# Attention maxima turned, split and moved by halves of the heads: one change to a fused attention and mixture kernel on one Trainium2 core

## The chip, the cores and the metric

The kernel runs on 1 core of one Trainium2 chip. The metric is the device time of one launch in microseconds (us), lower is better. Engines are named as in the profile: PE is TensorE (matmuls and transposes), PEld its weight loads, DVE is VectorE, ACT is ScalarE, POOL is GpSimd, SP is SyncE, which here only issues DMAs. Each engine runs its own instructions in program order, and engines wait for each other through semaphores.

## The reference

Two batches of 1024 rows of 512 numbers go through four layers, each added to its input: a gated attention with 4 heads, a mixture-scaled sign layer, an attention with 32 query heads and one shared key and value head, and the sign layer again. The change lies in the third:

```
qkv = layernorm(x) @ Wqkv                 # q: 32 heads of 16; k, v: one head of 16
scores = einsum('bqhd,bkd->bhqk', q, k) * 0.25 + slope[h] * (k_pos - q_pos)
scores = where(k_pos <= q_pos, scores, -1e30)
probs  = softmax(scores, axis=-1)
x = x + einsum('bhqk,bkd->bqhd', probs, v).reshape(B, S, 512) @ Wo
```

The softmax needs, for each query row and head, the maximum of its scores before the exponentials are taken.

## The kernel before

The 1024 queries of a batch are 8 tiles `qt` of 128 rows (NT = 8). For each tile the scores are made twice. Unit `max` has them with queries on the partitions: PE fills a pair buffer (three of 2 x 512 columns, the ring `pair`), and DVE reduces it to maxima (L1244), one column for each head. There are 152 such units in a batch: 4, 8, 16, 16, 20, 24, 32 and 32 for tiles 0 to 7. For tiles 4 to 7, whose keys need two chunks, DVE joins the two results by a minimum of the negated maxima (L1250). Unit `mt` ("turn" in this text) has PE transpose the 128 x 32 negated maxima of the tile (L1005), DVE split them into a high and a low part (`mT_hi` L1256, `mT_lo` L1258), and SP move both into rows of the stacked queries `qs` by 4 DMAs (L613). Unit `exp` then has the scores with keys on the partitions (L1015), the maximum already subtracted by those rows of `qs`; ACT writes the exponentials into one of six buffers `pb` (L824). Step `pv` multiplies them by the values (L871).

The exponentials are ordered in 72 groups of a batch. A group is (qt, half, kt): one half of the heads against one block of 128 keys, two `exp` units and, two groups later, one `pv` (LAG = 2). `exp qt.half.kt.gp` below names a unit. The maxima of later tiles are spread over the groups, at most 3 in one (MAX_RATE), so that the turn of tile qt is done LEAD = 4 groups before its first exponential; whatever doesn't fit goes ahead of the first exponential, in a list `first`. When a tile's last `pv` is done, `ot` (transpose back, L1031), `tt` (L1036) and `wo` (output projection, L1041) follow one, two and three visits to the values later. `mt`, `ot`, `tt` and `wo` share one buffer (`single`, a ring of one): each waits until DVE or ACT has taken the one before.

The stacked queries of two tiles are put together by a step `stack` of 28 DMAs on SP. Stacks 0 and 1 are made ahead of the maxima; stack 2 is placed in SP's order behind the turn of tile THIRD_BEHIND = 1, stack 3 behind that of tile MOVE_BEHIND = 4. From the 53rd `pv` of a batch on (TAIL_AT) parts of the next layer are put between the groups.

The first exponential of a tile waits on `max_moved[qt % 2]`, which counts the DMAs of the turns.

Of the kernel before, what the change touches and what calls it, by code (L numbers as in the profile page):

```python
# [15 lines left out]
P = 128  # L16
# [8 lines left out]
HEADS = (slice(0, HP), slice(HP, P))  # L25
G = HB // 2
GQ = 4
QR = 32
E = 8
EPS = 1e-5  # L30
# [25 lines left out]
def plan():  # L56
# [72 lines left out]
    for b in range(B):  # L129
# [112 lines left out]
def softmax_events():  # L242

    groups = [(qt, half, kt) for qt in range(NT) for half in range(2) for kt in range(qt + 1)]
    extra = [[] for _ in groups]
    at, room_left = len(groups), 0  # L250
    first = []
    for qt in reversed(range(NT)):
        start = qt * (qt + 1) - LEAD
        if at > start:
            at, room_left = start, MAX_RATE
        us = [("mt", qt)] + [("max", qt, c, g) for c in reversed(range(qt // TPC + 1))
                             for g in reversed(range(0, G, packed(qt, c)))]
        for u in us:
            if room_left == 0:
                at, room_left = at - 1, MAX_RATE  # L260
            (extra[at] if at >= 0 else first).insert(0, ("unit",) + u)
            if u[0] == "max":
                room_left -= 1
    ev = []
    waiting = []
    for n, (qt, half, kt) in enumerate(groups):
        ahead = extra[n]
        waiting.append((qt, half, kt))
        exps = [("unit", "exp", qt, half, kt, gp) for gp in range(2)]
        for what in GROUP_ORDER:  # L270
            if what == "exp":
                ev.append(exps.pop(0))
            elif what == "max" and ahead:
                ev.append(ahead.pop(0))
            elif what == "pv" and len(waiting) > LAG:
                q2, h2, k2 = waiting.pop(0)
                ev.append(("pv", q2, h2, k2))
                ev += after(q2, h2, k2)
        ev += ahead
    for q2, h2, k2 in waiting:  # L280
        ev.append(("pv", q2, h2, k2))
        ev += after(q2, h2, k2)

    return first, put_off(ev)


def after(qt, half, kt):
# [21 lines left out]
def build(nc, x_in, bv_q, bv_k, bv_v, wqkv_in, wo_in, w_in, bias_in, gate_in, ics_in, ocs_in, cq_in, ramp_in, out):  # L309
    units, events = plan()  # L310

    with ExitStack() as ctx:
# [222 lines left out]
        def tile_index(b, f, t):  # L535
            return (2 * b + f) * NT + t

        def last_max(b, qt):
            return unit_of["max", b, qt, qt // TPC, G - packed(qt, qt // TPC)]

        first_max = {}
        for u in units:
# [20 lines left out]
        def _(eng):  # L563
# [30 lines left out]
            for e in events:  # L594
                if e[0] == "stack":
                    move_stack(*e[1:])
                elif e[0] == "store":

                    _, b, t = e
                    eng.wait_ge(xf_added, tile_index(b, 1, t + 1) + 1)  # L600
                    eng.dma_start(ov[b, :, t:t + 2, :], x[:, t:t + 2, :]).then_inc(stored[t // 2], 16)
                    if b + 1 < B:

                        eng.wait_ge(stored[t // 2], 16 * (b + 1))
                        eng.dma_start(x[:, t:t + 2, :], xv[b + 1, :, t:t + 2, :]).then_inc(x_loaded[t // 2], 16)
                elif e[0] == "unit" and e[1]["kind"] == "mt":

                    b, qt = e[1]["args"]
# [219 lines left out]
        def _(eng):  # L828
# [47 lines left out]
            for e in events:  # L876
# [117 lines left out]
                                            after_q[mine, 0:HP].unsqueeze(1).to_broadcast([HP, n, HP]),  # L994
                                            start=False, stop=True, skip_group_check=n > 1)
                elif kind == "mt":
                    _, qt = args
                    if qt == 0:

                        eng.wait_ge(xa_added, HA * NC * (b + 1))  # L1000
                    if qt < TPC:
                        eng.wait_ge(*took_at(last_max(b, qt)))
                    else:
                        eng.wait_ge(max_ready, b * (NT - TPC) + qt - TPC + 1)
                    mm = eng.transpose(bank[0:HB, 0, 0:P], nmx[:, qt % 2, :], ident[:, :])  # L1005
                elif kind == "exp":

                    _, qt, half, kt, gp = args
                    g = (2 * half + gp) * GQ
                    if (half, kt, gp) == (0, 0, 0):  # L1010
                        eng.wait_ge(max_moved[qt % 2], 16 * 4 * ((b * NT + qt) // 2 + 1))
                        if qt == 0:
# [34 lines left out]
        def _(eng):  # L1047
# [96 lines left out]
            for e in events:  # L1144
# [91 lines left out]
                elif kind == "max":  # L1236
                    _, qt, c, g = args
                    w = width(qt, c)
                    o = mx[:, qt % 2, c, :] if qt >= TPC else nmx[:, qt % 2, :]
                    if 2 <= qt < TPC and g == 0:  # L1240
                        eng.wait_ge(filled, unit_of["mt", b, qt - 2]["k"] + 1)
                    n = packed(qt, c)
                    o = o.rearrange("p (j g) -> p j g", j=2)[:, :, g:g + n]
                    eng.tensor_reduce(o, bank[:, :, 0:n * w].rearrange("p j (a w) -> p j a w", a=n), AX.X, ALU.max,  # L1244
                                      negate=True).then_inc(dve_took, 1)
                    if u is last_max(b, qt) and qt >= TPC:

                        eng.wait_ge(*took_at(u))
                        eng.wait_ge(filled, unit_of["mt", b, qt - 2]["k"] + 1)
                        eng.tensor_tensor(nmx[:, qt % 2, :], mx[:, qt % 2, 0, :], mx[:, qt % 2, 1, :], ALU.min  # L1250
                                          ).then_inc(max_ready, 1)
                elif kind == "mt":
                    _, qt = args
                    if qt >= 2 or b > 0:
                        eng.wait_ge(max_moved[qt % 2], 16 * 4 * ((b * NT + qt) // 2))
                    eng.tensor_copy(mT_hi[:, qt % 2, :], bank[0:HB, 0, 0:P]).then_inc(max_split, 1)  # L1256
                    eng.wait_ge(max_split, b * NT + qt + 1)
                    eng.tensor_tensor(mT_lo[:, qt % 2, :], bank[0:HB, 0, 0:P], mT_hi[:, qt % 2, :].bitcast(F32),  # L1258
                                      ALU.subtract).then_inc(dve_took, 1)
                elif kind == "ot":  # L1260
                    _, qt, half = args
# [58 lines left out]
```

## Time and profile before

| | us |
|---|---|
| median of 3 runs | 1075.72 |
| lowest, highest | 1074.92, 1083.41 |
| the profiled execution, its own time | 1075.98 |
| its span | 1074.2 |
| PE busy | 910.3 (85%) |
| DVE busy | 605.3 (56%) |
| ACT busy | 452.5 (42%) |
| mean granted PE clock | 0.932 of full speed |

Busy times are those of one execution and of all stages. The stage that the change touches runs from 204 us to 525 us of the span in the first batch and from 722 us on in the second.

### The profile page before, as it was taken

Reading aid. Unit: us, or ns where it says so; the run is one execution under the profiler, and the core shown is the slowest. Engines: PE = TensorE matmul, PEld = TensorE weight load, DVE = VectorE, ACT = ScalarE, POOL = GpSimd, SP = SyncE. Lnnn points to the kernel's source line nnn. Section 1 sums busy time; section 2 is a strip of 40 time slices with the busy share of each in tenths; the row PEclk is TensorE's granted clock in tenths of the full one; section 3 lists DMA queues with packets and bytes.
Section 4 is the critical chain, followed back from the end, with each engine's and each line's share of the span. In section 5 each row is a group of like instructions: output and inputs, shape, how many; then the busy total and the mean of one; then the engine's idle time right before and its main releaser. Section 6 shows DMA issues by size and latency. Waiting matters only on the chain.

```text
span 1074.2 us, 14019 instructions
## 1 busy us (share of the span) xinstructions
PE 910.3 (85%) x5663; PEld 492.4 (46%) x5663; DVE 605.3 (56%) x885; ACT 452.5 (42%) x548; POOL 118.6 (11%) x165
## 2 busy tenths in 40 slices
PE   2799988888988888898896997887888888889976
PEld 2676745443333333353564775444333333334434
DVE  4433525587668858823354234548676877683414
ACT  1234222034554655566432422211454555656641
POOL 4521111100000000010322212010000000002010
PEclk9899979879999999999897999996999999998997
DMA  8000005440022000002010000362200400000001
GB/s 243 1 1 1 1 1 92 67 68 15 2 35 46 2 2 1 2 1 79 1 52 27 1 1 1 59 99 42 42 2 11 70 2 1 2 1 3 20 20 39
DMA packets 36729, 31.01 MB, mean 29 GB/s; under 512 B 9765, under 2 KB 31281, under 8 KB 36602
## 3 DMA queue, kind: packets, MB, share of 16 engines
q1 hardware_dynamic: 30464, 25.71, 12.5%
q10 hardware_dynamic: 6202, 4.42, 1.5%
q8 instruction: 45, 0.74, 0.3%
q14 instruction: 18, 0.15, 0.0%
HBM read 8.61 MB, written 4.19 MB: 12 GB/s over the span
## 4 chain that ended last, share of the span: by engine, by line
PE 64%; issue 11%; DVE 10%; ACT 10%; POOL 2%; ACTq 1%; DMA 1%; POOLq 0%; DVEq 0%
PE aux L871 13%; PE pair L1015 10%; ACT pb L824 7%; PE pair L916 6%; PE aux L1041 5%; PE aux L857 5%; PE pair L949 5%; PE pair L982 4%; DVE nmx L1244 3%; PE pair L957 3%; PE pair L907 2%; PE pair L925 2%; PE aux L1031 2%; DVE mx L1244 2%; PE pair L1024 1%
## 5 line engine op out<-in xcount | busy, mean ns | idle before, releaser
L824 ACT ACTIVATE pb<-pair 128x1024 f32<-128x1024 f32 x288 | 287.2, 1026 | 258.5 <-PE pair L1015 161.5
L1244 DVE TENSOR_REDUCE mx<-pair 128x2 f32<-128x1024 f32 (+3 forms) x216 | 244.0, 1181 | 42.7 <-PE pair L982 31.8
L1015 PE MATMUL pair<-qs,kst_all 64*128 64x512 f32 x576 | 138.5, 501 | 32.0 <-ACT pb L824 31.6
L871 PE MATMUL aux<-pb,vb 128*32 128x512 f32 x1152 | 160.0, 627 | 0.1
L982 PE MATMUL pair<-kst_all,qs 64*128 64x512 f32 (+3 forms) x768 | 145.6, 426 | 7.4 <-DVE nmx L1244 3.2
L1015 PEld LDWEIGHTS pair<-qs,kst_all 64*128 64x128 f32 x576 | 53.4, 192 | 137.1 <-ACT pb L824 70.3
L1244 DVE TENSOR_REDUCE nmx<-pair 128x2 f32<-128x768 f32 (+3 forms) x88 | 93.8, 1122 | 11.7 <-PE pair L993 11.4
L661 POOL TENSOR_TENSOR rstd<-ve,neghalf 128x4 f32<-128x4 f32 x16 | 16.2, 1015 | 746.1 <-DVE ve L1112 746.1
L982 PEld LDWEIGHTS pair<-kst_all,qs 64*128 64x128 f32 x768 | 72.5, 201 | 40.3 <-DVE mx L1244 20.1
L916 PE MATMUL pair<-work,xnT 128*128 128x512 f32 (+1 forms) x192 | 75.2, 537 | 5.6 <-DVE work L1158 5.3
L857 PE MATMUL aux<-work 128*128 128x128 f32 x576 | 69.1, 281 | 6.8 <-issue 6.8
L857 PEld LDWEIGHTS aux<-work 128*128 128x128 f32 x576 | 67.7, 197 | 7.6 <-issue 7.0
L949 PE MATMUL pair<-wT,h_split 128*128 128x512 f32 x256 | 69.2, 414 | 1.1 <-ACT h_split L787 1.1
L957 PE MATMUL pair<-xnT,wqkv 128*128 128x512 f32 x128 | 63.5, 653 | 4.9 <-ACT xnT L764 4.9
L907 PE MATMUL pair<-ident,xn 128*128 128x128 f32 x256 | 38.5, 315 | 29.5 <-DVE xn L1119 29.5
L1041 PE MATMUL aux<-wo,xnT 128*128 128x512 f32 x128 | 59.1, 605 | 1.8 <-ACT xnT L812 1.8
L764 ACT ACTIVATE xnT<-pair 128x1024 f32<-128x1024 f32 x28 | 27.6, 1023 | 68.4 <-PE pair L907 68.4
L949 PEld LDWEIGHTS pair<-wT,h_split 128*128 128x128 f32 x256 | 47.0, 194 | 17.8 <-issue 7.8
L916 PEld LDWEIGHTS pair<-work,xnT 128*128 128x128 f32 x192 | 38.2, 208 | 36.8 <-issue 26.9
L907 PEld LDWEIGHTS pair<-ident,xn 128*128 128x128 f32 x256 | 35.3, 166 | 35.0 <-issue 26.3
L989 PE MATMUL pair<-after_q,place 64*128 64x128 bf16 (+2 forms) x352 | 48.8, 272 | 0.0
L1150 DVE BATCH_NORM_STATS2 st<-x 128x6 f32<-128x512 f32 x64 | 40.0, 678 | 9.1 <-DMA x<-in_L_attn_a_x_dram 9.0
(142 smaller groups left out, 904.8 us busy)
## 6 DMA issues: line engine op xcount, KB each, us to landing
qs<-qT_hi SPq DMA_DIRECT2D x128, 64.0 KB, 2.4
x<-in_L_attn_a_x_dram SPq DMA_DIRECT2D x8, 512.0 KB, 3.8
qs<-narrow SPq DMA_DIRECT2D x32, 128.0 KB, 4.3
out_dram<-x SPq DMA_DIRECT2D x8, 512.0 KB, 2.8
qs<-q_early SPq DMA_DIRECT2D x32, 64.0 KB, 2.4
qs<-h_split SPq DMA_DIRECT2D x32, 64.0 KB, 2.4
signs<-in_L_ffn_weight_dram ACTq DMA_DIRECT2D x1, 1024.0 KB, 7.3
wqkv<-in_L_attn_b_Wqkv_dram ACTq DMA_DIRECT2D x8, 128.0 KB, 5.3
```

The source lines that it names most:

```text
L824: eng.activation(pb[:, n % NPB, :, :], bank[:, :, :], ACT.Exp).then_inc(act_took, 1)
L857: mm = eng.matmul(aux[n % 2][:, lo:lo + P], aw[m % 2][:, i, lo:lo + P], va[:, i, h * P:(h + 1) * P], start=(i == 0), stop=(i == t))
L871: mm = eng.matmul(aux[0][j * QR:(j + 1) * QR, :], vb[:, kt, :], pb[:, exp_index[u["k"]] % NPB, i, :], start=(kt == 0), stop=(kt == qt), ti ...
L907: mm = eng.transpose(bank[:, kt // 2, at:at + P], xn[:, t, kt * P:(kt + 1) * P], ident[:, :])
L916: mm = eng.matmul(bank[:, i - i0, w:CH], xnT[:, h, i * P:(i + 1) * P], qT[:, h, c * CH + w:(c + 1) * CH], start=True, stop=True)
L949: mm = eng.matmul(bank[:, 0, :], h[:, kt, t % TPC * P:(t % TPC + 1) * P], wT[:, kt, :], start=(h is h_hi and kt == 0), stop=(h is h_lo and ...
L957: mm = eng.matmul(bank[:, 0, :], wqkv[:, kt, k * P:(k + 1) * P], xnT[:, kt, c * CH:(c + 1) * CH], start=(kt == 0), stop=(kt == KT - 1))
L982: mm = eng.matmul(bank[:, i, a * w:(a + 1) * w], qs[mine, qt // 2 % NQS, g + a, qt % 2 * P:(qt % 2 + 1) * P], kst[qt // 2][mine, c * CH:c ...
L989: eng.matmul(last[i][:, :, w - P:w], lower[mine, :], after_q[mine, :].unsqueeze(1).to_broadcast([HP, n, P]), start=False, stop=False, skip ...
L1015: mm = eng.matmul(bank[:, i, :], kst[qt // 2][mine, kt * P:(kt + 1) * P], qs[mine, qt // 2 % NQS, g:g + GQ, qt % 2 * P:(qt % 2 + 1) * P], ...
L1041: mm = eng.matmul(bank[:, 0, :], attT[:, kt * P:(kt + 1) * P], wo[:, kt, :], start=(kt == 0), stop=(kt == KT - 1))
L1244: eng.tensor_reduce(o, bank[:, :, 0:n * w].rearrange("p j (a w) -> p j a w", a=n), AX.X, ALU.max, negate=True).then_inc(dve_took, 1)
```

## The change

Everything about a turn is now done for each half of the heads. `mt` takes a half: 16 columns are transposed, split and moved, in 32 turns of 4 DMAs instead of 16 turns. The maxima are ordered by half, and each half has a deadline of its own, 4 groups before the exponentials of that half. The minimum that joins two chunks is made for each half (8 in a batch where there were 4). `mT_hi` and `mT_lo` have one buffer for each half instead of one for even and one for odd tiles, and `max_moved` counts by half; each half's first exponentials wait for it. Inside the groups the turn is put behind the next `pv` (`turned_later`); in the list `first` it stays right behind its maxima. Stack 2 now follows the turn (1, half 1), stack 3 the turn (4, half 1).

```diff
+GH = G // 2
-                if e[1] == "mt" and e[2] == THIRD_BEHIND:
+                if e[1:4] == ("mt", THIRD_BEHIND, 1):
                     step("stack", b, 2)
-                if e[1] == "mt" and e[2] == MOVE_BEHIND:
+                if e[1:4] == ("mt", MOVE_BEHIND, 1):
                     step("stack", b, 3)
...
-    for qt in reversed(range(NT)):
-        start = qt * (qt + 1) - LEAD
+    for qt, half in reversed([(qt, half) for qt in range(NT) for half in range(2)]):
+        start = (qt + half) * (qt + 1) - LEAD
         if at > start:
             at, room_left = start, MAX_RATE
-        us = [("mt", qt)] + [("max", qt, c, g) for c in reversed(range(qt // TPC + 1))
-                             for g in reversed(range(0, G, packed(qt, c)))]
+        us = [("mt", qt, half)] + [("max", qt, c, g) for c in reversed(range(qt // TPC + 1))
+                                   for g in reversed(range(half * GH, (half + 1) * GH, packed(qt, c)))]
...
             elif what == "max" and ahead:
-                ev.append(ahead.pop(0))
+                ev.append(turned_later(ahead.pop(0)))
...
-        ev += ahead
+        ev += [turned_later(u) for u in ahead]
...
+def turned_later(u):
+    return ("late", 1, u) if u[1] == "mt" else u
...
-        mT_hi = sb("mT_hi", [HB, 2, P], F32R)
-        mT_lo = sb("mT_lo", [HB, 2, P], F32R)
+        mT_hi = sb("mT_hi", [HB // 2, 2, P], F32R)
+        mT_lo = sb("mT_lo", [HB // 2, 2, P], F32R)
...
-                            eng.dma_start(qs_words[r:r + 1, qt // 2 % NQS, :, qt % 2 * P:(qt % 2 + 1) * P],
-                                          m[j * G:(j + 1) * G, qt % 2, :].bitcast(F32)).then_inc(max_moved[qt % 2], 16)
+                            eng.dma_start(qs_words[r:r + 1, qt // 2 % NQS, half * GH:(half + 1) * GH,
+                                                   qt % 2 * P:(qt % 2 + 1) * P],
+                                          m[j * GH:(j + 1) * GH, half, :].bitcast(F32)).then_inc(max_moved[half], 16)
...
-                    mm = eng.transpose(bank[0:HB, 0, 0:P], nmx[:, qt % 2, :], ident[:, :])
+                    mm = eng.transpose(bank[0:HB // 2, 0, 0:P], nmx[:, qt % 2, half * HB // 2:(half + 1) * HB // 2],
+                                       ident[:, :])
...
-                    if (half, kt, gp) == (0, 0, 0):
-                        eng.wait_ge(max_moved[qt % 2], 16 * 4 * ((b * NT + qt) // 2 + 1))
-                        if qt == 0:
+                    if (kt, gp) == (0, 0):
+                        eng.wait_ge(max_moved[half], 16 * 4 * (mt_order(b, qt) + 1))
+                        if (qt, half) == (0, 0):
...
-                    if qt >= 2 or b > 0:
-                        eng.wait_ge(max_moved[qt % 2], 16 * 4 * ((b * NT + qt) // 2))
+                    n = mt_order(b, qt)
+                    if n > 0:
+                        eng.wait_ge(max_moved[half], 16 * 4 * n)
```

(`mt_order(b, qt)` is b * NT + qt.) The units of a batch, counted by groups:

| | before | after |
|---|---|---|
| maxima ahead of the first exponential | 19 | 11 |
| turns ahead of it | 2 | 3 |
| groups with 3, 2, 1, 0 maxima | 42, 3, 1, 26 | 43, 3, 6, 20 |
| of these, among the last 18 groups | 0, 0, 0, 18 | 5, 0, 1, 12 |
| turns inside the groups | 6 | 13 |
| of these, right behind an `ot`, `tt` or `wo` | 0 | 7 |

What the new order is on PE, at the end of the list `first` and in the groups (1.0.0) to (1.0.1). In the names, `aux<-ident,nmx` is the turn, `pair<-kst_all,qs` a maximum, `pair<-qs,kst_all` an exponential's scores, `aux<-pb,vb` a visit to the values, and `aux<-ident,xnT` at L1031 or L1047 an `ot`. Before, the only turn of this place is that of tile 2, right behind its last maximum:

```order
178 L871 MATMUL aux<-pb,vb 32x512 x4
179 L1015 MATMUL pair<-qs,kst_all 128x512 x2
180 L982 MATMUL pair<-kst_all,qs 128x384 x2
181 L989 MATMUL pair<-after_q,place 128x128 x2
182 L993 MATMUL pair<-after_q,place 128x64 x2
183 L982 MATMUL pair<-kst_all,qs 128x384 x2
184 L989 MATMUL pair<-after_q,place 128x128 x2
185 L993 MATMUL pair<-after_q,place 128x64 x2
186 L1005 MATMUL aux<-ident,nmx 32x128
187 L1015 MATMUL pair<-qs,kst_all 128x512 x2
```

The same engine and place after, with the turn (1, half 1) behind the first visit to the values and the turn (2, half 0) behind the second and an `ot`:

```order
155 L886 MATMUL aux<-pb,vb 32x512 x4
156 L1020 MATMUL aux<-ident,nmx 16x128
157 L1031 MATMUL pair<-qs,kst_all 128x512 x2
...
169 L1008 MATMUL pair<-after_q,place 128x64 x2
170 L886 MATMUL aux<-pb,vb 32x512 x4
171 L1047 MATMUL aux<-ident,xnT 128x128 x4
172 L1020 MATMUL aux<-ident,nmx 16x128
173 L1031 MATMUL pair<-qs,kst_all 128x512 x2
```

The turn of tile 2 has become two turns in other places; the first of them comes later in the order than the one before did.

SP's order before, in the first batch: the second tile's turn (rows 42 to 45), the 28 DMAs of stack 2 from row 46 on (`qs<-narrow`, then `qs<-qT_hi` and `qs<-h_split`), and behind them the turn of tile 2:

```order
44 L613 DMA qs<-mT_hi 1x16x128
45 L613 DMA qs<-mT_lo 1x16x128
46 L580 DMA qs<-narrow 16x16x128 x4
47 L588 DMA qs<-qT_hi 16x4x256
...
63 L588 DMA qs<-qT_hi 16x4x256
64 L613 DMA qs<-mT_hi 1x16x128
```

And after, where rows 50 to 53 are the turn (1, half 1) and rows 72 to 75 the turn (2, half 0):

```order
52 L627 DMA qs<-mT_hi 1x8x128
53 L627 DMA qs<-mT_lo 1x8x128
54 L594 DMA qs<-narrow 16x16x128 x4
55 L602 DMA qs<-qT_hi 16x4x256
...
71 L602 DMA qs<-qT_hi 16x4x256
72 L627 DMA qs<-mT_hi 1x8x128
```

The same 28 DMAs stand between the turns of tile 1 and tile 2 in both. What has moved is the turn ahead of them: before it stands in the list `first`, with 7 maxima between it and the first exponential; after it stands in the third group, with four `exp` units of tile 0 and one of tile 1 ahead of it.

## Rows read from the trace of the kernel before

**Rows 1.** The page's first part: busy time and share of the span.

```profile
PE 910.3 (85%) x5663; PEld 492.4 (46%) x5663; DVE 605.3 (56%) x885; ACT 452.5 (42%) x548; POOL 118.6 (11%) x165
```

**Rows 2.** PE in order of time, a group with three maxima (start, length, idle before).

```profile
433.89 0.50 PE L1015 MATMUL pair<-qs,kst_all 64*128 64x512 f32 x2
434.23 0.40 PE L982 MATMUL pair<-kst_all,qs 64*128 64x512 f32 x2
...
434.63 0.50 PE L982 MATMUL pair<-kst_all,qs 64*128 64x512 f32 x2
...
437.58 0.50 PE L1015 MATMUL pair<-qs,kst_all 64*128 64x512 f32 x2
```

**Rows 3.** The costliest groups by line: busy, mean of one, idle before.

```profile
L824 ACT ACTIVATE pb<-pair 128x1024 f32<-128x1024 f32 x288 | 287.2, 1026 | 258.5 <-PE pair L1015 161.5
L1244 DVE TENSOR_REDUCE mx<-pair 128x2 f32<-128x1024 f32 (+3 forms) x216 | 244.0, 1181 | 42.7 <-PE pair L982 31.8
```

**Rows 4.** PE in order of time, three groups without maxima behind a turn.

```profile
396.86 0.27 PE L1005 MATMUL aux<-ident,nmx 128*32 128x128 f32 x1 [1.88 <-DVE nmx L1250]
397.06 0.50 PE L1015 MATMUL pair<-qs,kst_all 64*128 64x512 f32 x2
397.49 1.07 PE L871 MATMUL aux<-pb,vb 128*32 128x512 f32 x8
...
403.37 1.06 PE L871 MATMUL aux<-pb,vb 128*32 128x512 f32 x8
```

**Rows 5.** Instructions on the maxima's tile: PE's waits in total, times.

```profile
  PE aux L1005: 34.6, 16
```

**Rows 6.** PE in order of time, the two turns ahead of the first exponential.

```profile
208.81 0.37 PE L1005 MATMUL aux<-ident,nmx 128*32 128x128 f32 x1 [2.48 <-DVE nmx L1244]
...
219.59 0.37 PE L1005 MATMUL aux<-ident,nmx 128*32 128x128 f32 x1 [2.34 <-DVE nmx L1244]
```

**Rows 7.** PE in order of time: first exponential, a turn, tile 2's first exponential.

```profile
225.28 0.80 PE L1015 MATMUL pair<-qs,kst_all 64*128 64x512 f32 x2
...
234.64 0.49 PE L1015 MATMUL pair<-qs,kst_all 64*128 64x512 f32 x2
...
237.42 0.27 PE L1005 MATMUL aux<-ident,nmx 128*32 128x128 f32 x1 [1.66 <-DVE nmx L1244]
...
249.49 0.50 PE L1015 MATMUL pair<-qs,kst_all 64*128 64x512 f32 x2 [0.36 <-ACT pb L824]
```

**Rows 8.** SP in order of time: turn 1, stack 2, turn 2.

```profile
220.62 0.50 SPq L613 DMA_DIRECT2D qs<-mT_hi  x1
...
223.06 3.58 SPq L580 DMA_DIRECT2D qs<-narrow  x4
...
243.62 0.59 SPq L613 DMA_DIRECT2D qs<-mT_hi  x1
...
245.52 0.59 SPq L613 DMA_DIRECT2D qs<-mT_lo  x1
```

**Rows 9.** The turns' DMAs, from issue to landing.

```profile
DMA to landing us min/median/max: 1.8/1.9/3.1
```

**Rows 10.** DVE in order of time, the list ahead of the first exponential.

```profile
204.05 4.62 DVE L1244 TENSOR_REDUCE nmx<-pair 128x8 f32<-128x1024 f32 x4
209.22 0.28 DVE L1256 CAST mT_hi<-aux 32x128 fp32r<-32x128 f32 x1 [0.55 <-PE aux L1005]
209.53 0.28 DVE L1258 TENSOR_TENSOR mT_lo<-aux,mT_hi 32x128 fp32r<-32x128 f32 x1
210.30 9.14 DVE L1244 TENSOR_REDUCE nmx<-pair 128x4 f32<-128x1024 f32 x8 [0.48 <-PE pair L993]
...
220.81 6.15 DVE L1244 TENSOR_REDUCE nmx<-pair 128x2 f32<-128x768 f32 x7 [0.21 <-PE pair L993]
```

**Rows 11.** PE behind a `wo`, in order of time.

```profile
256.04 0.66 PE L1031 MATMUL aux<-ident,xnT 128*128 128x128 f32 x4 [0.78 <-DVE x L1273]
```

**Rows 12.** Stretches around an idle PE; the column behind POOL is the granted clock.

```profile
505.90:510.90 5.00, 0.04 (x4) 0.00 (x0) 2.38 (x9) 1.25 (x2) 1.02 (x1) 0.81 0.19 72
510.90:512.00 1.10, 1.05 (x5) 1.08 (x6) 1.10 (x3) 0.00 (x0) 0.00 (x0) 0.50 0.00 0
512.00:514.00 2.00, 2.00 (x12) 2.00 (x11) 0.17 (x1) 1.02 (x1) 0.00 (x0) 0.50 0.04 8
516.00:518.00 2.00, 2.00 (x20) 0.57 (x22) 1.37 (x4) 1.49 (x2) 0.00 (x0) 1.00 0.00 0
```

More of the change, by code:

```diff
@@ L536, in tile_index, with last_max, mt_order, by_half @@
             return (2 * b + f) * NT + t
-        def last_max(b, qt):
-            return unit_of["max", b, qt, qt // TPC, G - packed(qt, qt // TPC)]
+        def last_max(b, qt, half):
+            return unit_of["max", b, qt, qt // TPC, (half + 1) * GH - packed(qt, qt // TPC)]
+        def mt_order(b, qt):
+            return b * NT + qt
+        def by_half(m):
+            return m.rearrange("p (h j g) -> p h j g", h=2, j=2)
         first_max = {}
@@ L606, in _ @@
                 elif e[0] == "unit" and e[1]["kind"] == "mt":
-                    b, qt = e[1]["args"]
+                    b, qt, half = e[1]["args"]
                     eng.wait_ge(*took_at(e[1]))
@@ L1009, in _ @@
                     g = (2 * half + gp) * GQ
-                    if (half, kt, gp) == (0, 0, 0):
-                        eng.wait_ge(max_moved[qt % 2], 16 * 4 * ((b * NT + qt) // 2 + 1))
-                        if qt == 0:
+                    if (kt, gp) == (0, 0):
+                        eng.wait_ge(max_moved[half], 16 * 4 * (mt_order(b, qt) + 1))
+                        if (qt, half) == (0, 0):
                             eng.wait_ge(*took_at(unit_of["v", b, NC - 1]))
@@ L1238, in _ @@
                     w = width(qt, c)
+                    half = g // GH
                     o = mx[:, qt % 2, c, :] if qt >= TPC else nmx[:, qt % 2, :]
-                    if 2 <= qt < TPC and g == 0:
-                        eng.wait_ge(filled, unit_of["mt", b, qt - 2]["k"] + 1)
+                    if 2 <= qt < TPC and g % GH == 0:
+                        eng.wait_ge(filled, unit_of["mt", b, qt - 2, half]["k"] + 1)
                     n = packed(qt, c)
-                    o = o.rearrange("p (j g) -> p j g", j=2)[:, :, g:g + n]
+                    o = by_half(o)[:, half, :, g % GH:g % GH + n]
@@ L1244, in _ @@
                     eng.tensor_reduce(o, bank[:, :, 0:n * w].rearrange("p j (a w) -> p j a w", a=n), AX.X, ALU.max,
                                       negate=True).then_inc(dve_took, 1)
-                    if u is last_max(b, qt) and qt >= TPC:
+                    if u is last_max(b, qt, half) and qt >= TPC:
+                        mine = slice(half * HB // 2, (half + 1) * HB // 2)
                         eng.wait_ge(*took_at(u))
-                        eng.wait_ge(filled, unit_of["mt", b, qt - 2]["k"] + 1)
-                        eng.tensor_tensor(nmx[:, qt % 2, :], mx[:, qt % 2, 0, :], mx[:, qt % 2, 1, :], ALU.min
+                        eng.wait_ge(filled, unit_of["mt", b, qt - 2, half]["k"] + 1)
+                        eng.tensor_tensor(nmx[:, qt % 2, mine], mx[:, qt % 2, 0, mine], mx[:, qt % 2, 1, mine], ALU.min
@@ L1251, in _ @@
                                           ).then_inc(max_ready, 1)
                 elif kind == "mt":
[L1253 to L1258 removed]
+                    _, qt, half = args
@@ L1259, in _ @@
+                    n = mt_order(b, qt)
+                    if n > 0:
+                        eng.wait_ge(max_moved[half], 16 * 4 * n)
+                    eng.tensor_copy(mT_hi[:, half, :], bank[0:HB // 2, 0, 0:P]).then_inc(max_split, 1)
+                    eng.wait_ge(max_split, 2 * n + half + 1)
+                    eng.tensor_tensor(mT_lo[:, half, :], bank[0:HB // 2, 0, 0:P], mT_hi[:, half, :].bitcast(F32),
                                       ALU.subtract).then_inc(dve_took, 1)
```

6 lines of the change are left out of this document (3 added, 3 removed).

## Prediction

> **What bounds the kernel now.** I began with the page's busy times [rows 1]: PE is busy 85% of the span, DVE 56%, ACT 42%. That alone would say that only PE's waits are worth anything. But the share is an average, so I then read the softmax stage in order of time. In a group with three maxima the first exponential's scores start at 433.89 and the next group's at 437.58, 3.69 us later [rows 2], and three reductions at a mean of 1.18 us are 3.54 us [rows 3]. So a full group goes at DVE's pace; over the stage I take 3.6 us. PE itself needs only 0.40 us for a maximum (434.23 to 434.63 in the same rows). A group without maxima takes (403.37 - 397.49) / 3 = 1.96 us, three of them lying between these two visits to the values [rows 4], near two exponentials of 1.03 us on ACT [rows 3]. The stage thus has two paces, and a third maximum in a group costs far more than a first.
>
> On top of that come the turns. PE stands still for 34.6 us in 16 waits before them [rows 5]. Four of the 16 lie ahead of a batch's first exponential, where DVE sets the pace anyway, the first batch's with 2.48 and 2.34 us [rows 6]; of the other twelve 1.66 us [rows 7] and 1.88 us [rows 4] are two. I take 2.04 us for each: 34.6 less some 10 us for the four early ones, over 12.
>
> The last thing I looked at is SP, because each turn ends with four DMAs there. One turn occupies it from 220.62 to 223.06, 2.44 us; stack 2 from 223.06 to 243.62, 20.56 us for 28 DMAs [rows 8]. The last DMA of turn 2 starts 1.90 us after the first, at 245.52, and lands about 1.9 us later [rows 9], at 247.4. The exponential that needs it starts at 249.49, and what it had waited for was ACT [rows 7]. So before the change this chain has only 2.1 us to spare.
>
> **The change, part by part**, for one batch; the second has the same order.
>
> *Ahead of the first exponential.* Eight maxima leave the list: one at 9.14 / 8 = 1.14 us and seven at 6.15 / 7 = 0.88 us, 7.3 us of a stretch in which DVE works without pause between the turns. One turn is added. Such a turn keeps DVE from reducing from 208.67 (204.05 + 4.62) to 210.30, 1.63 us [rows 10]. Sum -5.7 us: the first exponential starts at 219.6 in place of 225.28.
>
> *The groups.* There is one more with three maxima and five more with one, six fewer with none. A full group is 3.6 - 1.96 = 1.64 us longer than an empty one; for a single maximum I take PE's 0.40 us. Sum +1.6 + 2.0 = +3.6 us. The weak point is that 16 maxima go among the last 18 groups, where the next layer's work also stands. The count prices them at 5 x 1.64 + 0.4 = 8.6 us. Were PE alone the limit there, they would cost 16 x 0.40 = 6.4; were DVE, 16 x 1.18 = 18.9. So this sum lies between +1.4 and +13.9, and I keep +3.6, since DVE has little else to do there.
>
> *The turns.* Each was a transpose of 0.2 us (396.86 to 397.06 [rows 4]) and a wait. Six of them in the groups cost 6 x 2.24 = 13.4 us. After, there are thirteen. Behind the last maximum now come one exponential's scores (0.43 us, 397.06 to 397.49 [rows 4]) and a visit to the values (1.0 us), which cover some 1.5 of the 2.04 us, so I take 0.5 us for the six that stand alone. The other seven stand right behind an `ot`, `tt` or `wo`, and the single buffer must be taken first; the nearest row is the `ot` behind a `wo`, which waits 0.78 us for DVE [rows 11], and I take 0.8. Sum 6 x 0.5 + 7 x 0.8 + 13 x 0.2 = 11.2, against 13.4: -2.2 us. With no waits left it would be 2.6 - 13.4 = -10.8; with the old wait at all thirteen +15.7. This is the place where a gain was to be found, and halving eats most of it: waits shrink and double in number. Four more joining minima at about 0.2 us on DVE add 0.8.
>
> *SP, where I see a new wait.* Stack 2 stays behind tile 1's last turn, but that turn now stands in the third group, and the exponentials of tile 2 wait for the turn (2, half 0) behind the stack. First exponential 219.6; from there through the first visit to the values 9.36 us (225.28 to 234.64 [rows 7], the same units within one): the turn (1, half 1) starts at 229.0. DVE starts on it 0.4 us later and needs 0.6 (209.22 to 209.81 [rows 10]): 230.0. Its DMAs take SP to 232.4, the stack to 253.0, the last DMA of the next turn starts at 254.9 and lands at 256.8. PE would reach tile 2's first exponential at 249.49 less 5.7, less 0.7 for one short wait in place of a long one, plus 0.4 for a maximum more: 243.5. It stands 13.3 us: +13.3. Nothing hides this, because PE works in order: the next maxima, the visit to the values, `wo` and the following turns are all queued behind that exponential, so DVE and ACT run dry too. If the first exponentials come as late as before, the end moves later with them and the wait hardly changes; I allow 10 to 16.
>
> *The clock.* After PE had stood still from 505.9 to 510.9 the granted clock was 0.50 from 510.9 to 516, and 1.00 again after that [rows 12]. At 5 us on half clock, about half of it lost: +2.5 us, because a `wo`, pure PE work, follows the wait. Between 0 and 5.
>
> *Who else waits.* DVE now waits, before it splits a turn, for the turn of the same half one tile back to have landed. Every such pair is at least three groups apart, more than the 2.44 + 1.9 us, but for those behind the stack, where PE waits already. Stack 3 repeats the pattern with a longer distance: from the turn (4, half 1) SP needs 1.0 + 2.44 + 20.56 + 1.9 + 1.9 = 27.8 us until the turn (5, half 0) has landed; PE needs 4 x 3.6 + 3.7 for a `wo` + about 4.0 for the rest of the two end groups, and then 1.96 + 3.6, about 28. I count nothing and note that it is a near thing.
>
> Sum for a batch: -5.7 + 3.6 - 2.2 + 0.8 + 13.3 + 2.5 = +12.3 us; for two, +24.6. The profiled execution took 1075.98 (span 1074.2), 0.3 above the median of 1075.72, which is nothing here. 1075.98 + 24.6 gives 1100.6, rounded to **1100.5 us**.
>
> **A rule weighed against a row.** The rows have 28 issues on SP taking 20.56 us, 0.73 each, next to a landing of 1.9 us [rows 8, 9]. The Trainium skill, "DMA: Bandwidth & Descriptors", section "Issuing engines are not separate DMA queues", says that starting DMAs from several engines saves only the sequencer's time, "which is usually small relative to the DMA itself"; its rules for kernel authors advise issuing early and waiting late, so that the fixed cost overlaps. Read that way SP's order would not matter and a turn would be ready soon after its split. Here the issue time of the stack is ten times a landing, and the rows decide against that reading. By the rule the sum would lack the 13.3 and the 2.5 us and be -3.5 for a batch: 1069.
>
> **Rivals.** *The queue doesn't hold (faster, the other side).* If the turn (2, half 0) landed before 243.5, both the wait and the clock's price would go. What speaks for it: the stack is 20 us long only because of its issues, and the order could be eased by anything that starts it earlier. Against: SP's program has the 28 DMAs between the two turns, in plain sight. It decides from a stack of about 7 us on SP, a third of what it was. If the short waits also came out at half of my price (13 x 0.45 = 5.9, so -7.5 in place of -2.2), a batch would be at -5.7 + 3.6 - 7.5 + 0.8 = -8.8 and the kernel at 1058.
>
> *The turns' waits are gone and PE is the limit at the end of the stage, with the stall in place (no change).* -10.8 and +1.4 in the sum: -5.7 + 1.4 - 10.8 + 0.8 + 13.3 + 2.5 = +1.5, so 1079. Against it stands the single buffer, which 7 of 13 turns need right after another user.
>
> *DVE is the limit at the end of the stage, and stack 3 also holds a turn (much slower).* +10.3 for the late maxima and some 3 for the second queue: +25.6 for a batch, 1127. For it: the next layer's chain of small steps runs through DVE and ACT there, and a reduction behind a waiting step keeps PE's pair buffers full.
>
> **How the numbers follow.** A measurement of this kernel tells about 1% from no change, 1065 to 1086.5. My forecast has 0.72, the faster rival 0.06, no change 0.09, much slower 0.13. The range holds the wait of 10 to 16 us, most of what the turns and the late maxima leave open (about 7 us to either side for a batch), and reaches halfway into the last rival: 1084 to 1115. Faster 0.06, same 0.10, slower 0.84.
>
> **What would show it.** In the changed kernel's trace: PE standing 10 us or more once in each batch before the first exponential of tile 2, which it reaches some 14 us after the turn (1, half 1), with SP busy on stack 2 right up to a turn's four DMAs; granted clock 0.50 just behind it; the first exponential some 5.7 us earlier after the first reduction; PE's waits before the turns more numerous and under 1 us each, adding up to about 17 us in the groups of both batches; the late maxima of tile 7 lengthening the last groups by about 8 us. The prediction is wrong if the long wait isn't there, or if the waits before the turns keep 2 us each.

## The result

| | before | changed |
|---|---|---|
| median, us | 1077.43 (4 runs, 1074.92 to 1083.41) | 1109.13 (4 runs, 1107.95 to 1110.9) |
| ratio to before | 1 | 1.0278, 95% interval 1.024 to 1.0316 |
| the profiled execution, its span | 1075.98, 1074.2 | 1108.33, 1106.5 |
| granted PE clock | 0.932 | 0.917 |

The change makes the kernel slower by 2.8%. The predicted 1100.5 us is 8.6 us short; the range of 1084 to 1115 holds the result.

The long wait is there in both batches, and names its cause. PE in order of time in the changed kernel, around tile 2's first exponential in the first batch (start, length; in brackets the idle time before and what ended it):

```profile
221.48 0.77 PE L1031 MATMUL pair<-qs,kst_all 64*128 64x512 f32 x2
...
230.58 0.28 PE L1020 MATMUL aux<-ident,nmx 128*16 128x128 f32 x1
...
235.91 0.28 PE L1020 MATMUL aux<-ident,nmx 128*16 128x128 f32 x1 [0.81 <-DVE xnT L1287]
...
258.22 0.79 PE L1031 MATMUL pair<-qs,kst_all 64*128 64x512 f32 x2 [12.38 <-DMA qs<-mT_lo]
```

These answer to [rows 7]. The first line is the first exponential, the second the turn (1, half 1), which waits for nothing, the third the turn (2, half 0), transposed at 235.91. Its exponential starts only at 258.22. SP in order of time shows where the 22 us went, and answers to [rows 8]:

```profile
231.52 0.63 SPq L627 DMA_DIRECT2D qs<-mT_hi  x1
...
234.61 3.68 SPq L594 DMA_DIRECT2D qs<-narrow  x4
...
253.53 0.59 SPq L602 DMA_DIRECT2D qs<-qT_hi  x1
254.16 0.70 SPq L627 DMA_DIRECT2D qs<-mT_hi  x1
...
256.32 0.64 SPq L627 DMA_DIRECT2D qs<-mT_lo  x1
```

Stack 2 runs from 234.61 to 254.12, and the turn's four DMAs only after it. In the waits of the whole span this is one line (who waited for what: total, times, longest); two of the three are this place in the two batches, the third is a wait of 1.33 us for the turn (5, half 0) behind stack 3 in the second batch:

```profile
PE pair L1031 <- DMA qs<-mT_lo: 26.8, 3, 13.1
```

The granted clock (in the same stretches, the column behind POOL) is at half for most of the 4 us behind the wait and full again from 262:

```profile
244.00:258.00 14.00, 1.85 (x22) 1.08 (x20) 1.82 (x2) 2.10 (x3) 0.00 (x0) 0.63 0.54 86
258.00:262.00 4.00, 3.78 (x18) 1.37 (x19) 1.23 (x1) 1.02 (x1) 0.00 (x0) 0.60 0.02 4
262.00:268.00 6.00, 4.41 (x17) 1.83 (x15) 1.72 (x5) 0.00 (x0) 0.00 (x0) 1.00 0.00 0
```

The waits before the turns answer to [rows 5]. The list of what PE stood idle for before L1020, over 32 turns (us, times; a wait of the weight load and one of the matmul can both count):

```profile
  DVE nmx L1261: 29.1, 15
  DVE xnT L1287: 14.8, 16
  DVE mx L1261: 7.7, 6
  ACT xnT L827: 6.4, 8
  DVE x L1292: 4.8, 4
```

`xnT` by DVE, `xnT` by ACT and `x` are an `ot`, a `tt` and a `wo` ahead in the single buffer: more than a third of the idle time before turns has nothing to do with maxima. For the matmul alone, as in [rows 5], the waits add up to 26.6 us over the 32 turns. In the timeline the thirteen turns in the groups wait 0.81, 0.81, 0.69, 0.79, 0.81, 0.81, 0.69, 0.79 and 0.48 us, and four times not at all: 6.7 us in the first batch, where six turns had 12.3 before.

To see where the rest is, I cut both spans at the same events: the first reduction of a batch and the start of its last projection. The columns are the stretch, its length, busy time of PE, PEld, DVE, ACT and POOL, then the granted clock. First the kernel before, then the changed one:

```profile
204.05:525.15 321.10, 276.98 (x1976) 123.56 (x1973) 213.40 (x263) 167.22 (x185) 16.00 (x12) 0.94 0.11 22
525.15:721.87 196.72, 170.92 (x844) 117.19 (x844) 82.43 (x168) 58.82 (x89) 38.71 (x57) 0.93 0.17 32
721.87:1033.97 312.10, 271.32 (x1953) 118.25 (x1949) 206.97 (x246) 162.53 (x178) 10.11 (x7) 0.95 0.11 19
```

```profile
204.85:537.43 332.58, 277.05 (x1992) 123.82 (x1993) 219.83 (x283) 168.11 (x185) 15.98 (x12) 0.93 0.11 21
537.43:740.68 203.25, 176.28 (x832) 120.63 (x832) 82.42 (x168) 58.69 (x89) 38.58 (x57) 0.90 0.17 32
740.68:1064.50 323.82, 271.10 (x1969) 119.78 (x1969) 213.16 (x266) 163.47 (x178) 10.12 (x7) 0.94 0.10 18
```

The attention stage grew by 11.5 us in the first batch and 11.7 in the second, against a predicted 12.3. A second profile of the changed kernel (e8) has it at 334.6 and 325.7 us, 13.5 us more than before in each batch. The stretch between them has the same instructions in both kernels, but for 12 matmuls of one maximum that PE is ahead with in the kernel before (x844 against x832). It grew by 6.5 us at a clock of 0.90 instead of 0.93. That was no part of the sum.

### The profile page after: what moved, and what is told of

It reads as the page before. It is cut to its first block, busy times and chain, and to the rows that moved or that the text cites. A ratio compares the mean times of both kernels' runs of the same rounds, so it can differ in the third digit from the quotient of the medians.

```text
span 1106.5 us, 14215 instructions
## 1 busy us (share of the span) xinstructions
PE 919.3 (83%) x5679; PEld 498.6 (45%) x5679; DVE 617.1 (56%) x925; ACT 454.4 (41%) x548; POOL 118.4 (11%) x165
## 3 DMA queue, kind: packets, MB, share of 16 engines
q1 hardware_dynamic: 30464, 25.71, 12.3%
## 4 chain that ended last, share of the span: by engine, by line
PE 57%; issue 11%; DVE 10%; ACT 10%; SPq 6%; POOL 2%; DMA 2%; ACTq 1%; POOLq 0%; DVEq 0%
PE aux L886 11%; PE pair L1031 8%; ACT pb L839 7%; PE pair L931 6%; PE aux L1057 5%; PE aux L872 5%; PE pair L964 5%; SPq L602 4%; PE pair L997 4%; PE pair L972 3%; PE pair L940 2%; DVE mx L1261 2%; PE pair L922 2%; DVE nmx L1261 2%; DVE st L1166 2%
## 5 line engine op out<-in xcount | busy, mean ns | idle before, releaser
L1031 PE MATMUL pair<-qs,kst_all 64*128 64x512 f32 x576 | 135.8, 492 | 62.2 <-ACT pb L839 33.6
L1031 PEld LDWEIGHTS pair<-qs,kst_all 64*128 64x128 f32 x576 | 52.1, 188 | 159.2 <-ACT pb L839 78.2
L972 PE MATMUL pair<-xnT,wqkv 128*128 128x512 f32 x128 | 69.7, 706 | 4.9 <-ACT xnT L779 4.9
L972 PEld LDWEIGHTS pair<-xnT,wqkv 128*128 128x128 f32 x128 | 28.7, 231 | 40.9 <-issue 37.7
```

Source lines behind the costliest of these rows:

```text
L972: mm = eng.matmul(bank[:, 0, :], wqkv[:, kt, k * P:(k + 1) * P], xnT[:, kt, c * CH:(c + 1) * CH], start=(kt == 0), stop=(kt == KT - 1))
```

## The experiments

Kernels of one group ran on the same chip beside runs of the kernel before: e1 to e4 against 19 runs (median 1079.43), e5 to e7 against 11 (1079.28), e9 and e10 against 19 (1079.35). "Projection n" is the start of the nth `wo` of a batch, counted from its first reduction.

### e1: the stack behind the turn

```diff
-                if e[1:4] == ("mt", THIRD_BEHIND, 1):
+                if e[1:4] == ("mt", 2, 0):
                     step("stack", b, 2)
```

> The changed kernel with one edit: stack 2 is issued behind the turn (2, half 0) instead of in front of it, so that tile 2's first exponentials no longer wait for 28 DMAs of SP. Theory, SP's order is the cost: PE's wait of 12.4 to 13.1 us before tile 2's first exponential is gone in both batches, with most of the half-clock stretch behind it; the turn (2, half 1) now stands behind the stack and may bring back a wait of 0 to 3 us before its exponentials. The changed kernel's 1109.1 less 2 x (12.7 + 1 - 2) gives about 1086, between 1081 and 1091. Rival, the wait only shows a lag that the vector engine or the late maxima would bring anyway: the time stays above 1100 and PE's waits turn up at L1261's reductions instead.

Measured: 1075.98 us, ratio to before 0.9961 (0.9931 to 0.999). One edit of the order on SP takes back all of the loss. The same three stretches in this kernel:

```profile
203.10:521.69 318.59, 276.09 (x1992) 123.49 (x1993) 219.79 (x283) 168.19 (x185) 15.97 (x12) 0.95 0.11 22
521.69:721.93 200.24, 173.69 (x832) 119.43 (x832) 82.45 (x167) 58.68 (x89) 38.59 (x57) 0.91 0.16 31
721.93:1031.94 310.01, 271.89 (x1969) 119.62 (x1969) 213.27 (x266) 163.57 (x178) 10.09 (x7) 0.95 0.11 19
```

The stage is 14.0 and 13.8 us shorter than in the changed kernel: the wait of 12.4 and 13.1 us and about 1 us more. Against the second profile of the changed kernel, whose waits are 13.1 and 13.9 us, it is 16.0 and 15.6 us shorter. What goes beyond the wait is thus 0.7 to 2.9 us, and half clock is its likely cause. No new wait of note replaced it; the turn (2, half 1) behind the stack had slack, and only one wait for a turn's DMA is left, 1.19 us at tile 5 in the second batch. I had expected 1086; 10 us too much, of which about 4 is the new wait that I had allowed for and that didn't come (2 us a batch) and the rest lies outside the stage.

### e4: the stacks on GpSimd

```diff
             for e in events:
+                if e[0] == "stack" and e[2] >= 2:
+                    move_stack(*e[1:])
                 if e[0] == "norm":
```

with SP keeping stacks 0 and 1.

> The changed kernel with stacks 2 and 3 issued by GpSimd instead of SP, all else as changed. Theory, it is SP's issue time and nothing else: the wait before tile 2's first exponential is gone fully, 1109.1 - 2 x 13.9 = 1081 (1078 to 1086), as long as GpSimd issues its 28 DMAs in under 45 us, after which the maxima of tile 4 would wait. Rival, the DMAs themselves (their bytes on the 16 engines) hold the small turn DMAs up, whoever issues them: a wait of over 5 us stays and the time is above 1095.

Measured: 1074.18 us, ratio 0.9958 (0.9933 to 0.9984). No turn waits for its DMAs any more. GpSimd in order of time, the first and last line of stack 2, then those of stack 3:

```profile
208.99 2.46 POOL L727 DMA_DIRECT2D qs<-narrow  x4 [0.31 <-POOL kst_all L711]
...
223.01 0.51 POOL L735 DMA_DIRECT2D qs<-qT_hi  x1
245.45 2.23 POOL L727 DMA_DIRECT2D qs<-narrow  x4 [21.93 <-PE pair L1035]
...
259.25 0.51 POOL L735 DMA_DIRECT2D qs<-qT_hi  x1
```

28 issues take 14.5 and 14.3 us here, most of them 0.51 us each, and the 64 KB ones land at 3.3 us instead of 2.4. But the edit does more than change the issuer. GpSimd has no turns ahead of the stack in its order, so stack 2 starts 25.6 us earlier than in the changed kernel (234.61) and is over before the turn (1, half 1). The turn (2, half 0), issued from 236.48 on, has no stack beside it, so e4 alone doesn't separate SP's issue time from the stack's bytes.

Two other readings do. In the changed kernel SP issues the DMAs of stack 2 one right behind the other, and the turn's last DMA, issued at 256.32 right behind it, lets PE go at 258.22: 1.90 us, the landing of [rows 9]. The turn was late because it was issued late. And in e4 other turns do fall beside a stack: their four issues take 2.7 to 3.9 us (for the turn (0, half 1) 3.5 us, 212.91 to 216.42), in place of 2.7 us in the changed kernel (213.30 to 215.98), and no exponential waits for them. The rival, that the stack's bytes hold a turn up, can thus account for about 1 us of the wait, not for 12.

### e2: the later turn alone, on whole tiles

```diff
-                ev.append(ahead.pop(0))
+                ev.append(turned_later(ahead.pop(0)))
...
-        ev += ahead
+        ev += [turned_later(u) for u in ahead]
```

on the kernel before, with nothing split.

> The kernel before with one part of the change alone: the whole turn is put behind the next visit to the values, nothing is split by halves, deadlines and the third stack's place stay. Theory, the waits before the turns are real time of PE and the visit covers them: the twelve waits of 2.04 us inside the groups shrink to some 0.5 to 0.8 us each, -15 to -18 us, so about 1061 (1058 to 1066), a new small wait of under 1 us before the exponentials of tiles 6 and 7 counted in. Rival, the waits were time in which ACT and DVE caught up, and the pace of the groups gives it back: 1071 to 1077.

Measured: 1064.44 us, ratio 0.9863 (0.9812 to 0.9915), 1.4% faster than before and the best kernel of the study. The six waits of the first batch's groups, 12.3 us before, are 0.81, 0.69, 0.80, 0.81, 0 and 0.49, 3.6 us together. The stage takes 314.2 and 304.9 us, against 321.1 and 312.1: -6.9 and -7.2, of 8.7 us of waits saved. The rival, that the waits let DVE and ACT catch up so that the pace gives the time back, holds for a fifth of it at most.

### e3: halves without the later turn

```diff
-    return ("late", 1, u) if u[1] == "mt" else u
+    return u
```

> The changed kernel without the later turn: halves, deadlines and stack as changed, but each turn stands right behind its last maximum. Theory: the thirteen waits of a batch go from 0.52 us on average back to about 2.0 (+19 us), while the turn (1, half 1) comes some 6 us earlier, so that the wait behind the third stack is 5 to 8 us in place of 12.7; sum about +12 for a batch, 1134 (1125 to 1142). Rival, the waits before turns cost nothing and the stack alone counts: -6 for a batch, 1096.

Measured: 1144.41 us, ratio 1.06 (1.054 to 1.066). The list of what PE stood idle for before its 32 turns, in which one wait often counts twice (weight load and matmul; the matmul's own waits are 63.2 us over the 32):

```profile
  DVE nmx L1261: 56.1, 29
  DVE nmx L1268: 33.8, 16
  DVE mx L1261: 33.0, 14
  issue: 10.9, 5
```

Thirteen turns in a batch's groups wait 1.9 us on average, hardly less than the 2.04 us of whole turns, and the wait behind the stack is 5.7 us. The time is 10 us over what I expected. The granted clock is 0.896, with 72 us at half clock in the first stage, where the changed kernel has 44 and 51 in its two profiles. So the later turn is worth 35 us to a kernel that is split, against 15 to one that isn't; both are net, and in the split kernel it also makes the wait behind the stack some 7 us longer in each batch.

### e9: halves with the whole tile's deadline

```diff
-        start = (qt + half) * (qt + 1) - LEAD
+        start = qt * (qt + 1) - LEAD
```

with the later turn, stack 2 behind the turn (1, half 1) as in the change.

> Turned, split and moved by halves, the turn later, but both halves with the deadline that the whole tile had (19 maxima ahead, 42 full groups, as before), stack 2 behind the turn (1, half 1), which is again ahead of the first exponential. Theory, splitting by itself only costs: two more turns in the list at 1.6 us and six more in the groups at 0.2 + 0.7 us, +8.6 us a batch over the kernel with the whole turn later (1064.4), about 1082; then the halves' own deadlines had won back some 6 us (1076). Rival, splitting is free and the deadlines are what costs: about 1064.

Measured: 1078.55 us, ratio 0.9991 (0.9965 to 1.0018). The stage is 321.0 and 310.6 us, 6.8 and 5.7 more than with whole turns (e2). Splitting by itself costs 14 us in the medians (1078.55 - 1064.44) and buys nothing. In the first batch 3.8 us of it stand ahead of the first exponential, 25.06 us after the first reduction in place of 21.23, for two more turns in the list. In the groups the waits of turns are 6.1 us in place of 3.6, and six more transposes take 0.2 us each.

Against e1, which differs from this kernel in the halves' own deadlines and in stack 2's place, it is 2.6 us slower, where I had expected some 6, and the two intervals overlap. In e1 the first exponential comes 9.2 us earlier (15.9 us after the first reduction), but the stage is only 2.4 us shorter (0.6 in the second batch): the maxima that left the list cost nearly as much in the groups.

### e10: the last tile's maxima early

```diff
-        start = (qt + half) * (qt + 1) - LEAD
+        start = (qt + half * (qt < NT - 1)) * (qt + 1) - LEAD
```

on e1.

> The changed kernel with stack 2 behind the turn (2, half 0), and the maxima of the last tile's second half with the first half's deadline, so that none stands among the last 18 groups. Theory, a maximum costs the same wherever it stands: the stretch from the sixth projection to the seventh falls from 62.6 us to 54 to 55 us, and the groups ahead of it grow by 6 to 9 us: 1074 to 1079 in all. Rival, beside the next layer's work a maximum costs more than in a full group: 1062 to 1068.

Measured: 1077.29 us, ratio 0.9973 (0.9942 to 1.0003), against e1's 1075.98: no difference that the two intervals can tell. In the first batch the stretch from the sixth projection to the seventh falls from 62.6 to 55.3 us, and the two ahead of it grow from 38.5 and 44.4 to 44.6 and 48.8. Sixteen maxima were moved. The last two stretches fall by 8.2 us together (the last from 52.2 to 51.3), 0.5 us for each, and the two early ones grow by 10.4 us, 0.65 us for each. So a maximum is no dearer among the late groups than in an early one, and moving it gains nothing. The rival is out.

### e5, e6, e7: at most two maxima in a group

```diff
-MAX_RATE = 3
+MAX_RATE = 2
```

on e1 (e5), on e2 (e6) and on e4 (e7).

> The changed kernel with stack 2 behind the turn (2, half 0), and MAX_RATE = 2: at most two maxima in a group. The counts become 28 to 30 maxima ahead of the first exponential in place of 11 and 61 groups with two in place of 43 with three. Theory, a full group goes at the vector engine's pace of 3.6 us, one with two maxima at PE's of 2.5, an empty one at 1.96: by counts 226.7 us of groups and list a batch become 208.9, so 2 x 17.8 off 1076: about 1041 (1035 to 1052, since the longer list has PE nearly idle and on half clock). Rival, PE's visits, projections and turns already fill the vector engine's pace, so the counts mislead: 1065 to 1080.

> The kernel before with the later turn (not split) and MAX_RATE = 2: 46 maxima ahead of the first exponential, 53 groups with two, 19 with none. By the same counts 233.8 us a batch become 223.1: 2 x 10.7 off 1064.4, about 1043; with the list's idle PE on half clock rather 1045 to 1055. It tells whether splitting by halves is worth anything: theory, the halves' own deadlines let maxima stand in the last groups of each tile, so the split kernel is some 2 to 10 us faster than this one at two a group. Rival, the split's doubled turns cost as much as the even spread gives, and this one is the faster.

> The changed kernel with stacks 2 and 3 on GpSimd and MAX_RATE = 2. Theory: as the one with stack 2 placed later, within 4 us (about 1041), since with two a group neither has a turn behind a stack that an exponential needs at once. Rival: GpSimd's stack is late for the maxima of tile 4, which now come earlier, and PE waits before them: 5 us or more slower than the other.

Measured: 1112.51 (ratio 1.0321, 1.0288 to 1.0354), 1104.53 (1.0245, 1.0218 to 1.0272) and 1112.39 (1.0316, 1.0284 to 1.0347). They are 36 to 40 us slower than e1, e2 and e4, where I expected 10 to 35 us to be won; no theory or rival had that. Two comparisons among them came out: e7 is within 4 us of e5 (0.1 us), and e6 is faster than e5, by 8 us, as its rival had it. PE in order of time in e5, two groups with two maxima each:

```profile
430.67 0.50 PE L1031 MATMUL pair<-qs,kst_all 64*128 64x512 f32 x2
...
433.71 0.49 PE L1031 MATMUL pair<-qs,kst_all 64*128 64x512 f32 x2
...
435.66 0.50 PE L997 MATMUL pair<-kst_all,qs 64*128 64x512 f32 x2 [0.65 <-ACT pb L839]
...
437.19 0.49 PE L1031 MATMUL pair<-qs,kst_all 64*128 64x512 f32 x2
```

They take 3.04 and 3.48 us, not 2.5, hardly less than a group with three [rows 2]. DVE is not the limit in them; it stands idle 0.15 to 0.76 us before each reduction. PE is stopped by a pair buffer that ACT hasn't emptied. The likely cause is the ring of three buffers used in turn: with two exponentials and two maxima a group the buffers shift, and a maximum's scores wait for the exponential three fills back. That was read from the trace and not tested with another ring. What is shown is the pace, and that it is too slow for what it carries: the first exponential of a batch now comes 38.0 us (e5) and 51.8 us (e6) after the first reduction, in place of 15.9 and 21.2, and from the first projection to the sixth the groups win back only 3.4 and 5.3 us.

### e8, e11, e12: the same kernels profiled again

> The changed kernel once more, for a second profile. From the end of the first batch's attention (its last projection) to the second batch's first reduction no instruction differs from the kernel before, yet it took 203.2 us against 196.7, with 41 us of half clock in it against 27. Theory, that is where the half-clock stretches fall in an execution: the stretch differs between executions by several us with the same instructions, here between 196 and 204 us, with its time rising by half of its half-clock time. Rival, the changed stage hands over later or fuller queues and the stretch is always 6 to 7 us longer: 203 us again with 41 us of half clock.

> The kernel before, profiled a second time. Its first profile took 1075.98 us, near the low end of its later runs (1073.6 to 1084.7, median 1079.3), and had 27 us of half clock and 196.7 us between the two attention stages; nine profiles of kernels with split turns had 200.2 to 204.8 us there, three with whole turns 196.7 to 196.9. Theory, chance of the execution: a profile of 1078 us or more shows 199 to 203 us between the stages, more half clock there, and the two attention stages unchanged at 321 and 312 us within 1 us. Rival, whole turns always hand over so that the stretch is 197 us: then it stays 197 whatever the time, and what varies is elsewhere.

> As the run before it, a third profile of the kernel before: theory, 197 to 203 us between the stages, rising by about half of the half-clock time in it; rival, 197 us again.

The changed kernel took 1111.67 us, the kernel before 1076.23 and 1079.26. The stretch between the two attention stages in e8, then in the two of before:

```profile
538.75:743.51 204.76, 177.10 (x832) 120.92 (x832) 82.40 (x167) 58.93 (x89) 38.60 (x57) 0.89 0.16 31
```

```profile
525.29:722.11 196.82, 170.92 (x844) 117.23 (x844) 82.41 (x168) 58.82 (x89) 38.67 (x57) 0.93 0.16 31
```

```profile
525.09:726.05 200.96, 174.70 (x844) 119.43 (x844) 82.39 (x167) 58.88 (x89) 38.60 (x57) 0.91 0.17 32
```

The third profile of before has 201.0 us and clock 0.91, with its attention stages at 321.3 and 311.2 us. So the stretch does vary with the execution alone, by at least 4 us, and goes with the clock. The profile that I predicted from was near the low end. But before had 197 in two of three profiles, e2 and e6 (whole turns) in their one each, and no profile of a split kernel came below 200.2 (nine of them, up to 204.8). So part of the growth of this stretch may be the change's, some 3 us or more, or it may be chance. That is open.

## Why the prediction was right or wrong

Point by point, for the first batch, the profiled execution of before beside that of the changed kernel:

| step | predicted | measured |
|---|---|---|
| first exponential, from the first reduction | -5.7 | -4.6 (21.2 to 16.6); -5.4 in e8 |
| turn (1, half 1) has its DMAs issued at | 230.0 | 231.5 |
| stack 2 on SP | 20.56 | 19.5 |
| tile 2's exponential | 256.8 | 258.2 |
| PE's wait before it | 13.3 | 12.4 (13.1 in the second batch; 13.1 and 13.9 in e8) |
| half clock behind it | +2.5 | 0.7 to 2.9 (what e1's stages are shorter by beyond the wait, not all of it shown to be clock) |
| waits of turns in the groups, less before's | 8.6 - 12.2 | 6.7 - 12.3 |
| tile 7's late maxima | +8.6 | +8.7 (sixth to last projection, 106.1 to 114.8 us, the last tile's turns in it) |
| the stage | +12.3 | +11.5, and +11.7 in the second batch; +13.5 in both in e8 |

**Right**: the sign, and the mechanism of the loss. SP's order was read as the place where a new wait arises, and the wait was priced to about 1 us. e1 changes that order alone and the wait is gone; the rows of SP and of PE show that what took the time was SP's issuing, not the landing. On the Trainium skill's "DMA: Bandwidth & Descriptors", section "Issuing engines are not separate DMA queues": the trace goes against reading "usually small" as "negligible". 28 issues at 0.70 us held up a 1.9 us landing.

**The step that missed**: the sum took everything outside the two attention stages as unchanged, and the kernel's own time from one execution ("0.3 above the median, which is nothing here"). The measured growth is 32.3 us of span, of which 23.2 are the two stages; 6.5 are the stretch between them at a lower clock, 0.8 stands before and 1.8 after. Those 9.1 us are about what the forecast lacks. Later runs of before have medians of 1079.3 to 1079.4 and lie between 1073.6 and 1084.7, so the base was some 3 us low and uncertain by far more than the 0.3 that I named. The stages, not the base, were what the rows could give.

**Misread in the rows: the price of a maximum.** The prediction says that a group without maxima takes 1.96 us, as the mean of three [rows 4], and that "a third maximum in a group costs far more than a first". The third of those groups has a maximum. The visits to the values at that place in the kernel before:

```profile
399.15 1.06 PE L871 MATMUL aux<-pb,vb 128*32 128x512 f32 x8
401.15 1.07 PE L871 MATMUL aux<-pb,vb 128*32 128x512 f32 x8
...
403.05 0.40 PE L982 MATMUL pair<-kst_all,qs 64*128 64x512 f32 x2
403.37 1.06 PE L871 MATMUL aux<-pb,vb 128*32 128x512 f32 x8
...
406.42 1.06 PE L871 MATMUL aux<-pb,vb 128*32 128x512 f32 x8
...
409.89 1.06 PE L871 MATMUL aux<-pb,vb 128*32 128x512 f32 x8
```

From 397.49 on the five groups have 0, 0, 1, 2 and 3 maxima and take 1.66, 2.00, 2.22, 3.05 and 3.47 us. An empty group is 1.83 us, and the first, second and third maximum add 0.4, 0.8 and 0.4 us here: the third is no dearer than the first. The sum hardly felt it, because a full group less an empty one moves only from 1.64 to 1.77 us. The 16 late maxima, priced at 8.6 us or 0.54 each, came out at 8.7 with the last turns in it. But e5 to e7 were built on the two paces, with 2.5 us for a group with two maxima, and e5 missed by 70 us.

**Luck in the sum.** The turns' gain was put at -2.2 and measured some -4 (6.7 - 12.3 us of waits and 1.4 us for seven more transposes), because a turn whose maxima are long done doesn't wait at all, four times in thirteen. The gain ahead of the first exponential was put some 1 us too high. The stage came out within about 1 us because misses of this size fell to both sides.

**The rivals.** "The queue doesn't hold" is out by the wait itself. "The turns' waits are gone" is out: 6.7 us are left in the first batch, all but 1.3 us of it behind an `ot`, `tt` or `wo` in the single buffer (the seven waits of 0.69 to 0.81; the other two, 0.79 and 0.48, are a last minimum). "Stack 3 also holds a turn" came true in small: 1.33 us, in one batch.

## What to carry to other kernels

When a step is moved later, look at every queue that its last instruction stands in, and at what has stayed put there. Here 28 DMAs, placed "behind turn 1", followed that turn from an idle stretch into one where the next turn came 5 us later, and SP's order cost 14 us a batch; naming the place by the work that it must not hold up would have prevented it. Measured one part at a time, from before's 1079.4 us: the later turn takes 15 us off (e2, 1064.4), the halves add 14 (e9, 1078.6), their own deadlines with stack 2 kept behind the turn (2, half 0) take off 2.6 (e1, 1076.0), which the intervals don't tell from nothing, and stack 2 ahead of that turn adds 33 (1109.1). Moving a wait behind independent work was worth it. Cutting the turn in two left each wait about as long (1.9 us in e3 against 2.04 before) and doubled the number of turns.

Don't price a mixed schedule by the busy time of its parts: a group's pace with a shared ring of buffers depends on the order of its users, and one look at such a group would have told: the kernel before has groups with two maxima, and they take 3.05 us, not 2.5.

## What the runs showed of the hardware

Issuing one `qs<-qT_hi` DMA of a stack took SP 0.59 to 0.66 us and GpSimd 0.51 us, with landings of 2.4 and 3.3 us; over a whole stack of 28 the mean was 0.70 to 0.73 us on SP and 0.51 to 0.52 on GpSimd. A turn's four issues on SP took 2.7 us alone and 2.7 to 3.9 us while GpSimd issued a stack. The same 196.7 us of instructions took 201.0 us in another execution of the same kernel when the granted clock was 0.91 instead of 0.93 there, so single profiles of this kernel aren't comparable to better than about 5 us outside the stretch under study. The kernel with 32 waits of about 2 us and two of 5.7 us had the lower clock (e3, 0.896 to 0.905 in its four runs) than the one with a wait of 12 to 13 us in each batch (0.912 to 0.917 in five). The two differ in both kinds of wait, so this doesn't tell what one wait costs.
